# Experts on tokens sorted by expert: 84 gathered blocks of 128 rows instead of all 16 experts on all tokens

## The chip, the cores and the metric

The kernel runs on one core of one Trainium2 chip. The metric is the time of one execution on the device in microseconds (us); the median of three timed runs is given, and one further execution was recorded by the hardware profiler. Everything is float32. The engines are TensorE (PE; PEld is its weight load), VectorE (DVE), ScalarE (ACT), GpSimd (POOL) and SyncE (SP), which only issues transfers.

## The reference

The layer takes 2048 tokens of 256 channels. It returns x + attention(xn) + experts(xn), where xn is the layer norm of x.

```
# attention: a gated delta rule, 16 heads of 128 x 128 state, token by token
Sk = St @ kt;  err = Sk - vt
St = a[..., None] * St - (b * err)[..., None] * kt
ot = St @ qt                      # then norm per head, gate, Wo
# experts: 16 of width 448, the best 4 per token
logits = xf @ gate_inp.T
topv, topi = top_k(logits, 4);  w = softmax(topv)
dense_w = zeros(n, 16).at[arange(n)[:, None], topi].set(w)
u = einsum('nc,ehc->neh', xf, W_up);  g = einsum('nc,ehc->neh', xf, W_gate)
y = einsum('neh,ech,ne->nc', silu(g) * u, W_down, dense_w)
```

q, k and v come from projections with a causal convolution of four taps and a silu; a, b and an output gate from projections with a sigmoid.

## The kernel before

Four stages follow each other. Each is a block of instructions for all engines, and a block ends for all engines together.

1. norm_phase (L112) loads x, the constants and, on SyncE's queue, the five projection weights (10.5 MB). It makes xn, beta and the router's logits (tile dense), and stores betas. SyncE waits for that store at the end.
2. projection_phase (L248) projects and convolves, and writes k, q, v, a and the gate to the DRAM tensor spill. Its transfers are the rows spill<-st.
3. recurrence_phase (L435) solves the recurrence in 64 chunks of 32 tokens (m = 0 to 63) for all 16 heads, and works through the experts in the gaps. This is the longest stage.
4. output_phase (L1276) norms and gates the recurrence's output in 16 tiles of 128 tokens, multiplies by Wo (L1385) and adds to yacc (L1438), which starts as x and has collected the experts' results.

A chunk of the recurrence goes like this. TensorE makes the products of keys and queries with each other (gram_heads, L860) and with the state (L945). VectorE solves a triangular system over the 32 tokens: four leaves of eight tokens, each seven dependent pairs of a product into tmp and an addition into z (the function leaf, through the helpers at L1134 and L1137). After a leaf VectorE writes uc. TensorE transposes it (level_turn, L907), ScalarE copies it to uts, and TensorE multiplies it with a matrix of gram products (level_sum, L922); VectorE scales the sum and adds it to z. There are three such levels. A fourth turn (uc of 512 columns) goes into the state update: state sums on TensorE (L975), additions into state on VectorE, transposes of z, us and the state (L984 to L1000) and last the sums over short distances (L1015). GpSimd prepares decay products one chunk ahead (prepare), makes kb (L773), then us after the fourth uc (L837, L839), and the product at L844.

The gram products of chunk m + 1 go out to DRAM and are scattered there into block diagonals by small transfers on SyncE's queue (grams_of, L661), then read back to leafm, gram, grams and kqd. VectorE multiplies leafm by decay (leaf_matrix) late in chunk m, just after the fourth uc.

Experts run as eight pairs (the outer loop, a hardware loop of 8 turns) by four token blocks of 512 (two chunks each). In each unit (pair, token block) there are seven tiles of 128 hidden columns and eight output tiles of 128 tokens, so a chunk has four slots, in which the function experts places, at fixed points of each engine's program, TensorE's gate and up matmuls (L874), ScalarE's silu (L1048), VectorE's product (hT), TensorE's down matmuls (L895) and VectorE's scaled addition into yacc (L1153). Slot 0 stands ahead of the first level's turn, slots 1 to 3 behind the level sums. All 16 experts are computed for all tokens; the scalar from dense is zero where an expert was not chosen. Three outputs of a unit are carried into the next. The weights of a pair (wu, wg, wd) are loaded from SyncE's queue in the last token block of the pair before. On TensorE the wait for the first down weights (wd_in) stands ahead of the first gram_heads.

The function routing (L592) runs on VectorE at the start of the stage: ranks of the 16 logits by pairwise comparison, the weights of the best four, and their order by pair in dense.

Within one engine the order is the order of the program text. Between engines it is set by semaphores; Counted holds one and at(r, j) gives the value after j events of round r. Each engine's expert instructions stand in its program between the steps of the chunk, so an expert instruction that waits holds up the chunk's next step on that engine.

## Time and profile before

| | |
|---|---|
| timed runs | 4007.76, 4016.65, 4022.7 us; median 4016.65 |
| profiled execution | 4024.88 us, span 4023.1 us |
| mean granted TensorE clock | 0.906 |
| TensorE busy | 3461.4 us, 86% |
| VectorE busy | 2979.1 us, 74% |
| ScalarE, GpSimd busy | 1485.6 us, 37%; 1681.9 us, 42% |
| DMA | 425.38 MB, mean 106 GB/s |
| stages from the timeline | norm to 50, projection to 634, recurrence to 3778, output to the end |

The span is the time from the first to the last recorded instruction; the profiled execution's own time has 1.8 us more around it. Busy shares are means over four stages of different kinds.
### The profile page before, as it was taken

The numbers are of one execution on the slowest core, as the hardware profiler recorded it, in microseconds if no ns is written. First come the engines' busy times: TensorE is split into PE (matmuls) and PEld (weight loads), VectorE is DVE, ScalarE is ACT, GpSimd is POOL, SyncE is SP. The second block draws the span as 40 slices with busy tenths as digits, with TensorE's granted clock in tenths as the row PEclk, the third lists the DMA queues.
The fourth block names the chain that finished last, engine by engine and source line by source line (L and its number), as shares of the span: only waits on it lengthen the run. The fifth ranks groups of instructions, "written<-read, shape, count | busy, mean of one in ns | idle before, by whom it ended". The sixth has DMA issues, their size and how long they took to land. (4 is left out here: it accounts for less than half of the span.)

```text
span 4023.1 us, 61641 instructions
## 1 busy us (share of the span) xinstructions
PE 3461.4 (86%) x15400; PEld 2283.6 (57%) x15400; DVE 2979.1 (74%) x7648; ACT 1485.6 (37%) x3290; POOL 1681.9 (42%) x2545
## 2 busy tenths in 40 slices
PE   8999992888888888888888888888888888888899
PEld 6888882555555555555555555555555555555466
DVE  5888886777777777777777777777778777777544
ACT  4666661233232323322323223323323332323465
POOL 2555554444444444444444444444444444444100
PEclk8999995988898889888888898889889888988899
DMA  6444444333333333333333332333333333332443
GB/s 235 150 156 156 156 156 162 84 86 90 101 83 78 88 96 82 83 97 96 78 92 103 88 78 78 101 85 81 91 100 85 80 96 101 83 78 78 152 160 106
DMA packets 508835, 425.38 MB, mean 106 GB/s; under 512 B 249280, under 2 KB 438208, under 8 KB 498880
## 3 DMA queue, kind: packets, MB, share of 16 engines
q1 hardware_dynamic: 480112, 317.96, 26.7%
q10 hardware_dynamic: 28368, 103.56, 9.2%
q8 instruction: 117, 1.92, 0.2%
q14 instruction: 238, 1.95, 0.2%
HBM read 300.25 MB, written 125.38 MB: 106 GB/s over the span
## 5 line engine op out<-in xcount | busy, mean ns | idle before, releaser
L1137 DVE TENSOR_TENSOR z<-z,tmp 128x112 f32<-128x112 f32 (+8 forms) x1984 | 669.6, 338 | 66.5 <-DVE tmp L1134 5.8
L895 PE MATMUL bank<-wd,hT 128*128 128x256 f32 (+1 forms) x2072 | 540.9, 393 | 2.0 <-DVE yacc L1153 2.0
L874 PE MATMUL bank<-xn,wg 128*128 128x512 f32 x896 | 542.1, 737 | 0.0
L837 POOL TENSOR_TENSOR tmpq<-z,suf 128x256 f32<-128x256 f32 x64 | 47.5, 742 | 1170.9 <-DVE uc L1134 1170.9
L399 DVE SCALAR_TENSOR_TENSOR st<-bank,cw,st 128x256 f32<-128x256 f32 x1152 | 463.1, 476 | 95.9 <-ACT st L365 95.9
L1134 DVE TENSOR_TENSOR tmp<-leafm,z 128x112 f32<-128x112 f32 (+6 forms) x1792 | 492.8, 275 | 55.0
L895 PEld LDWEIGHTS bank<-wd,hT 128*128 128x128 f32 (+1 forms) x2072 | 367.9, 188 | 220.3 <-issue 188.7
L874 PE MATMUL bank<-xn,wu 128*128 128x512 f32 x896 | 423.5, 594 | 0.0
L1048 ACT ACTIVATE hT<-bank 128x512 f32<-128x512 f32 x224 | 133.7, 597 | 766.6 <-PE bank L874 739.8
L1029 ACT COPY uts<-bank 128x128 f32<-128x128 f32 (+2 forms) x320 | 112.8, 373 | 736.3 <-PE bank L907 460.2
L907 PE MATMUL bank<-cst,uc 128*128 128x128 f32 x512 | 113.3, 303 | 292.2 <-DVE uc L1134 292.1
L330 PE MATMUL bank<-xn,w 128*128 x1536 | 359.3, 383 | 1.7 <-DVEq L385 1.7
L975 PE MATMUL bank<-kn,tmp 128*128 128x512 f32 x512 | 304.6, 726 | 55.5 <-ACT tmp L1029 55.5
L874 PEld LDWEIGHTS bank<-xn,wg 128*128 128x128 f32 x896 | 225.4, 258 | 191.9 <-issue 169.5
L420 POOL TENSOR_TENSOR st<-st,sg 128x768 f32<-128x768 f32 x129 | 233.4, 1809 | 241.1 <-ACT sg L354 232.0
L1057 ACT ACTIVATE state<-state,tot 128x128 f32<-128x128 f32 x1024 | 319.8, 391 | 0.0
L330 PEld LDWEIGHTS bank<-xn,w 128*128 128x128 f32 x1536 | 291.9, 190 | 47.2 <-issue 1.8
L922 PE MATMUL bank<-gram,uts 128*128 128x256 f32 x512 | 237.1, 584 | 87.8 <-ACT uts L1029 73.4
L874 PEld LDWEIGHTS bank<-xn,wu 128*128 128x128 f32 x896 | 172.2, 192 | 229.2 <-issue 229.2
L1137 DVE TENSOR_TENSOR state<-state,bank 128x512 f32<-128x512 f32 x256 | 176.1, 688 | 165.7 <-PE bank L975 162.9
L907 PEld LDWEIGHTS bank<-cst,uc 128*128 128x128 f32 x512 | 57.8, 141 | 403.8 <-DVE uc L1134 382.9
L791 POOL TENSOR_TENSOR decay<-decay,inb 128x64 f32<-128x64 f32 (+5 forms) x390 | 248.0, 636 | 54.7 <-DVE leafm L1134 18.0
(130 smaller groups left out, 5913.3 us busy)
## 6 DMA issues: line engine op xcount, KB each, us to landing
spill<-st SPq DMA_DIRECT2D x136, 640.0 KB, 6.1
inb<-spill ACTq DMA_DIRECT2D x66, 1024.0 KB, 6.9
leafm<-leaf_dram SPq DMA_DIRECT2D x65, 896.0 KB
gram<-g_dram SPq DMA_DIRECT2D x130, 256.0 KB, 5.7
grams<-gq_dram SPq DMA_DIRECT2D x65, 384.0 KB
nb<-betas ACTq DMA_DIRECT2D x66, 256.0 KB, 7.5
kqd<-kqd_dram SPq DMA_DIRECT2D x65, 256.0 KB
ospill<-ob ACTq DMA_DIRECT2D x65, 256.0 KB, 3.1
```

The source lines that it names most:

```text
L330: mm = pe.matmul(taps_ps[h % 2][i], w3[i][:, k, cols], xn3[:, k, bass.ds(b * BLK, HALO + BLK)], start=(k == 0), stop=(k == KT - 1))
L399: ins = dve.scalar_tensor_tensor(out=acc, in0=taps_ps[h % 2][i][:, tap:tap + BLK].rearrange("p (c t) -> p c t", c=CPP), scalar=cw[:, w0:w0 ...
L420: pool.tensor_tensor(kqv, kqv, sg3[h % 2], ALU.mult).then_inc(silu_done.sem, 1)
L791: ins = pool.tensor_tensor(column(decay, j)[:, :, 1:], column(decay, j + 1), al[:, :, j + 1:j + 2].broadcast_to([P, NM, n]), ALU.mult)
L874: mm = pe.matmul(bank[:], wt[:, (slot * KT + k) * P:(slot * KT + k + 1) * P], xn3[:, k, bass.ds(b * TB + HALO, TB)], start=(k == 0), stop= ...
L895: mm = pe.matmul(output_bank[j][:, 0:HID], htile(t)[lo:hi, tok:tok + P], wd[lo:hi, t * HID:(t + 1) * HID], start=(i == 0), stop=(i == len( ...
L907: mm = pe.transpose(bank_t[:, g * P:(g + 1) * P], src[:, g * P:(g + 1) * P], ident)
L922: mm = pe.matmul(bank_c[:, g * 256:(g + 1) * 256].rearrange("p (x n) -> p x n", x=2), ut[:, g * P:(g + 1) * P], block, start=True, stop=True)
L975: pe.matmul(bank_z[g % 2][:], utc[:, g * P:(g + 1) * P], kn[:, g * 512:(g + 1) * 512], start=True, stop=True).then_inc(s_mm.sem, 1)
L1057: ins = act.activation(own, own, ACT.Identity, scale=tot[c][:, h:h + 1])
L1134: return dve.tensor_tensor(o, x, y, ALU.mult)
L1137: return dve.tensor_tensor(o, x, y, ALU.add)
```

## The change

The experts are no longer computed for all tokens. Routing now finds for each token its four experts (max, max_index), and for each of the 8192 (token, choice) pairs a row number in a list that is sorted by expert and padded to blocks of 128 rows: counts per expert by a matmul over all partitions, the number of blocks per expert, their starting rows, and a running count over the 16 tiles of tokens. The row numbers stay in slots, the weights in share. From the block starts comes, for each of 84 blocks (and a few spare ones), the expert that it belongs to, as row indices widx into the new weight tensor wE (rows of 2816 numbers, 11,264 bytes: gate, up and down of one expert for one partition).

Two new DRAM tensors hold the sorted rows: xs (11,392 rows of 256, input) and ys (10,880 rows, output). In the norm stage SyncE clears xs with zeros from one row, and waits for that at the end of the stage. At the head of the recurrence TensorE turns xn back to token rows (32 transposes, eight copies by ScalarE into xtok). In the first eight chunks GpSimd scatters xtok to xs: 64 indirect transfers of 128 rows of 1 KB, eight per chunk. These chunks hold no expert work. After them ScalarE waits for all scatters and loads the first three blocks.

The other 56 chunks (a hardware loop of 7 turns of eight chunks) hold 84 blocks, three in every two chunks. The places of the slots are the same, now called windows 0 to 7 of a pair of chunks. A block is loaded by ScalarE's queue (128 KB), transposed by TensorE (block_turn) and copied (xgT); gate and up are computed in two halves of 8 matmuls of 128 columns (block_up), with a silu of 256 columns on ScalarE and a product of 256 columns on VectorE for each; block_down has 4 matmuls of 256 columns; ScalarE copies the result and stores it to ys. GpSimd gathers the weights of each block by an indirect transfer of 128 rows (gather), three per pair of chunks: two in the even chunk, one in the odd. It does so between its wait for the block_down that frees a buffer and us; the wait stands ahead of kb (beta_k). VectorE no longer adds into yacc here. SyncE loads no expert weights, and the wait for wd ahead of gram_heads is gone.

In the output stage GpSimd gathers for each tile of 128 tokens its four rows per token from ys (64 indirect transfers of 128 rows of 1 KB), and VectorE adds them to yacc with four scaled additions of 256 columns, each waiting for the one before, after its wait for the tile's product with Wo.

```diff
@@ norm_phase, sync
+            sp.dma_start(xs.rearrange("(p n) c -> p n c", p=P),
+                         zrow[:].unsqueeze(1).broadcast_to([P, ROWS // P, HID])).then_inc(xs_clear, 16)
             sp.wait_ge(negated, NB4)
...
             sp.wait_ge(beta_out, 16)
+            sp.wait_ge(xs_clear, 16)
@@ recurrence_phase, gpsimd
+            def gather(i, index):
+                pool.indirect_dma_start(wbuf[i], None, wE, bass.IndirectOffsetOnAxis(ap=index, axis=0)
+                                        ).then_inc(w_in[i], 16)
+            def scatter(t):
+                for r in range(TOPK):
+                    j = t * TOPK + r
+                    pool.indirect_dma_start(xs, bass.IndirectOffsetOnAxis(ap=slots[:, j:j + 1], axis=0),
+                                            xtok[:, t * HID:(t + 1) * HID], None).then_inc(scat_in, 16)
...
+                prepare(m + 1, 1 - c, n + c)
+                pool.wait_ge(ktr_mm.sem, ktr_mm.at(m, 1))
+                if q is not None:
+                    pool.wait_ge(idx_cp.sem, idx_cp.at(q, b + 1))
+                    pool.wait_ge(y_mm.sem, y_mm.at(q, b * PER + 2 + c))
+                beta_k(c, n + 1)
+                if q is not None:
+                    if c == 0:
+                        gather(2, wcur[:, b * PER:b * PER + 1])
+                        gather(0, wcur[:, b * PER + 1:b * PER + 2])
+                    else:
+                        gather(1, wcur[:, b * PER + 2:b * PER + 3])
+                else:
...
+                    for t in (2 * m, 2 * m + 1):
+                        scatter(t)
@@ recurrence_phase, tensor
-            pe.wait_ge(wd_in[1], 16)
             gram_heads(0, 0)
...
+            def experts(m, q, b, c, slot):
+                if q is None:
+                    return
+                window = 4 * c + slot
+                if window in (0, 5):
+                    pe.wait_ge(cs_used.sem, cs_used.at(m, 0))
+                if window == 0:
+                    block_down(q, b - 1, 2)
+                    block_up(q, b, 0, 0)
+                elif window in (1, 4):
+                    block_up(q, b, 0 if window == 1 else 1, 1)
+                elif window in (2, 5):
+                    block_turn(q, b, 1 if window == 2 else 2)
+                    block_down(q, b, 0 if window == 2 else 1)
+                elif window in (3, 6):
+                    block_up(q, b, 1 if window == 3 else 2, 0)
+                else:
+                    block_up(q, b, 2, 1)
+                    block_turn(q, b, 0)
@@ recurrence_phase, vector
-                        if slot < FT:
-                            dve.wait_ge(silu_done.sem, silu_done.at(n, slot + 1))
-                            mul(htile(slot), htile(slot), bank_up[:]).then_inc(h_done.sem, 1)
-                        for j in SLOT_OUTPUTS[slot]:
-                            output(n, j)
+                        at = {0: (0, 0), 1: (0, 1), 3: (1, 0), 4: (1, 1), 6: (2, 0), 7: (2, 1)}
+                        if q is not None and 4 * c + slot in at:
+                            i, half = at[4 * c + slot]
+                            dve.wait_ge(silu_done.sem, silu_done.at(q, 2 * (b * PER + i) + half + 1))
+                            mul(hcols(half), hcols(half), (bank_up if half else bank_gate)[0:FP, 256:512]
+                                ).then_inc(h_done.sem, 1)
@@ output_phase, vector
                 acc = yacc[:, bass.ds(t * HID, HID)]
+                dve.wait_ge(yg_in[x], (t - x) * 32 + 64)
+                for r in range(TOPK):
+                    dve.scalar_tensor_tensor(out=acc, in0=yg[x][:, r * HID:(r + 1) * HID],
+                                             scalar=share[:, bass.ds(t * TOPK + r, 1)], in1=acc, op0=ALU.mult,
+                                             op1=ALU.add).then_inc(summed.sem, 1)
+                    dve.wait_ge(summed.sem, summed.at(t, r + 1))
@@ output_phase, gpsimd
+                for r in range(TOPK):
+                    j = t * TOPK + r
+                    pool.indirect_dma_start(yg[x][:, r * HID:(r + 1) * HID], None, ys,
+                                            bass.IndirectOffsetOnAxis(ap=slots[:, j:j + 1], axis=0)
+                                            ).then_inc(yg_in[x], 16)
```

## Rows read from the trace of the kernel before

**Rows 1.** Busy time by windows: window, length, each engine's busy (records), clock, DMA, GB/s
```profile
700.00:3500.00 2800.00, 2382.93 (x10809) 1476.51 (x10808) 2137.82 (x5671) 846.82 (x2065) 1222.02 (x2047) 0.90 0.33 89
3800.00:4000.00 200.00, 200.00 (x676) 125.93 (x674) 87.24 (x130) 135.90 (x198) 0.00 (x0) 1.00 0.46 150
```
**Rows 2.** Waits, 700 to 3500: who waited for whom, us, times, longest
```profile
PE bank L907 <- DVE uc L1134: 267.2, 170, 2.7
DVE tmp L1134 <- PE bank L922: 215.9, 175, 2.4
```
**Rows 3.** Groups by form, 700 to 3500: count, busy us, mean ns, idle before
```profile
L874 PE MATMUL bank<-xn,wg 128*128 128x512 f32 x816 | 491.9, 735 | 0.0
L874 PE MATMUL bank<-xn,wu 128*128 128x512 f32 x818 | 386.7, 594 | 0.0
L895 PE MATMUL bank<-wd,hT 128*128 128x256 f32 x1398 | 342.5, 381 | 0.0
...
L1134 DVE TENSOR_TENSOR hT<-hT,bank 128x512 f32<-128x512 f32 x204 | 138.7, 680 | 3.8 <-ACT hT L1048 3.4
...
L1153 DVE SCALAR_TENSOR_TENSOR yacc<-bank,dense,yacc 128x256 f32<-128x256 f32 x233 | 109.0, 478 | 23.3 <-PE bank L895 22.6
```
**Rows 4.** Timeline of one chunk: start, duration, instruction, idle before and releaser
```profile
2016.76 0.29 DVE L1134 TENSOR_TENSOR uc<-z,suf 128x128 f32<-128x128 f32 x1
...
2019.06 0.29 DVE L1134 TENSOR_TENSOR tmp<-bank,pre 128x128 f32<-128x128 f32 x1 [0.78 <-PE bank L922]
...
2023.52 0.69 DVE L1134 TENSOR_TENSOR uc<-z,sufc 128x512 f32<-128x512 f32 x1
...
2024.29 0.74 POOL L837 TENSOR_TENSOR tmpq<-z,suf 128x256 f32<-128x256 f32 x1 [18.31 <-DVE uc L1134]
...
2027.09 0.69 DVE L1137 TENSOR_TENSOR state<-state,bank 128x512 f32<-128x512 f32 x1 [0.16 <-PE bank L975]
...
2032.51 1.50 PE L1015 MATMUL bank<-grams,uts 128*128 128x128 f32 x12
```
**Rows 5.** Windows, end of the norm stage and spill stores of the next
```profile
40.00:50.00 10.00, 9.24 (x44) 9.13 (x44) 0.42 (x1) 0.00 (x0) 0.00 (x0) 0.50 0.07 14
70.00:80.00 10.00, 10.00 (x48) 8.69 (x47) 7.97 (x20) 7.20 (x15) 6.07 (x6) 1.00 1.09 383
```
**Rows 6.** Timeline, head of the recurrence
```profile
658.66 1.08 PE L860 MATMUL bank<-inb,kb 128*32 128x64 f32 x32 [47.48 <-DMA wd<-wdT_dram]
...
686.67 2.03 DVE L1134 TENSOR_TENSOR leafm<-leafm,decay 128x1792 f32<-128x1792 f32 x1 [1.04 <-DMA leafm<-leaf_dram]
```
**Rows 7.** Timeline, state sums of two chunks
```profile
2025.78 2.97 PE L975 MATMUL bank<-kn,tmp 128*128 128x512 f32 x4 [0.86 <-ACT tmp L1029]
...
2271.28 1.95 PE L975 MATMUL bank<-kn,tmp 128*128 128x512 f32 x4 [0.95 <-ACT tmp L1029]
```
**Rows 8.** Timeline, leafm in five chunks, and TensorE after a jump of the loop
```profile
2168.05 2.19 DVE L1134 TENSOR_TENSOR leafm<-leafm,decay 128x1792 f32<-128x1792 f32 x1
...
2215.97 2.02 DVE L1134 TENSOR_TENSOR leafm<-leafm,decay 128x1792 f32<-128x1792 f32 x1
...
2228.81 1.08 PE L860 MATMUL bank<-inb,kb 128*32 128x64 f32 x32 [2.87 <-issue]
2229.82 7.09 PE L945 MATMUL bank<-inb,stateT 128*128 128x64 f32 x32
...
2270.13 2.19 DVE L1134 TENSOR_TENSOR leafm<-leafm,decay 128x1792 f32<-128x1792 f32 x1
...
2317.31 2.02 DVE L1134 TENSOR_TENSOR leafm<-leafm,decay 128x1792 f32<-128x1792 f32 x1
...
2362.70 2.18 DVE L1134 TENSOR_TENSOR leafm<-leafm,decay 128x1792 f32<-128x1792 f32 x1
```
**Rows 9.** Timeline, the 80-column addition beside GpSimd and without it
```profile
2004.88 1.19 DVE L1137 TENSOR_TENSOR z<-z,tmp 128x80 f32<-128x80 f32 x1
...
2014.38 0.24 DVE L1137 TENSOR_TENSOR z<-z,tmp 128x80 f32<-128x80 f32 x1
```

More of the change, by code:

```diff
@@ L33 @@
 F = 448
[L34 to L38 removed]
+FT = 4
+FP = F // FT
+PAIRS = 8
+NTB = 4
 CH = 32
@@ L432, in _, with recurrence_phase @@
             finish(NR, 0, 1, HH - 1)
-def recurrence_phase(nc, ps, spill, ospill, betas, wupT, wgT, wdT, xn3, yacc, ident, dense, onesd, ties):
+def recurrence_phase(nc, ps, spill, ospill, betas, xs, ys, wE, xn, xn3, cst, ident, iota, pidx, dense, ones, onesd,
+                     slots, share):
     bank_z = ps[0:2]
@@ L624, in routing, with rows_of @@
-            link(dve.tensor_tensor(ties, ident, onesd[:], ALU.subtract))
-            link(dve.tensor_scalar(chosen, rank, float(TOPK), None, ALU.is_lt))
+            def rows_of(ap, e=E):
+                return ap.rearrange("p (n e) -> p n e", e=e)
+            tiles = range(TT)
+            for t in tiles:
+                ins = dve.max(vals[:, t * 8:t * 8 + 8], dense[:, t * E:(t + 1) * E])
+            link(ins)
+            for t in tiles:
+                ins = dve.max_index(found[:, t * 8:t * 8 + 8], vals[:, t * 8:t * 8 + 8], dense[:, t * E:(t + 1) * E])
@@ new lines, in block_down @@
+            def block_down(q, b, i):
+                j = b * PER + i
+                pe.wait_ge(ye_cp.sem, ye_cp.at(q, j + 1))
+                pe.wait_ge(h_done.sem, h_done.at(q, 2 * j + 2))
+                for f in range(FT):
+                    lo = KT * 2 * F + f * HID
+                    mm = pe.matmul(bank_y[:, 0:HID], hT[0:FP, f * P:(f + 1) * P], wbuf[i][0:FP, lo:lo + HID],
+                                   start=(f == 0), stop=(f == FT - 1))
+                mm.then_inc(y_mm.sem, 1)
@@ L927, in _, with chunk @@
             pe.wait_ge(in_done[0], 16)
-            pe.wait_ge(wd_in[1], 16)
             gram_heads(0, 0)
+            pe.wait_ge(count_rows, 1)
+            pe.matmul(bank_y[:, 0:E], upper, rows, start=True, stop=True)
+            pe.matmul(bank_y[:, E:2 * E], ones[:], rows, start=True, stop=True).then_inc(count_mm, 1)
+            for i in range(TT // 2):
+                if i >= 2:
+                    pe.wait_ge(xt_done, i - 1)
+                for x in range(4):
+                    t, k = 2 * i + x // 2, x % 2
+                    mm = pe.transpose((bank_up if i % 2 else bank_gate)[:, x * P:(x + 1) * P],
+                                      xn3[:, k, HALO + t * P:HALO + (t + 1) * P], ident)
+                mm.then_inc(xt_mm, 1)
+            pe.wait_ge(xt_done, TT // 2)
             pe.wait_ge(cleared, 1)
-            with pe.Fori(0, PAIRS) as p:
-              for b in range(NTB):
-                n = p * NTB + b
-                for c in range(2):
+            def chunk(p, q, b, c):
+                    n = p * NTB + b
                     m = n * 2 + c
@@ L1073, in _ @@
             gram_copy(0)
+            for s in y_out:
+                act.sem_inc(s.sem, s.per)
+            for i in range(TT // 2):
+                act.wait_ge(xt_mm, i + 1)
+                copy(xtok[:, i * 512:(i + 1) * 512], (bank_up if i % 2 else bank_gate)[:]).then_inc(xt_done, 1)
             act.activation(uts[:, 0:1], ident[:, 0:1], ACT.Silu).then_inc(table_in, 1)
@@ L1078, in _, with chunk @@
             act.wait_ge(zeroed, 48)
-            with act.Fori(0, PAIRS) as p:
-              for b in range(NTB):
-                n = p * NTB + b
-                for c in range(2):
+            def chunk(p, q, b, c):
+                    n = p * NTB + b
                     m = n * 2 + c
@@ L1162, in _, with chunk @@
             leaf_matrix(0, 0, 0)
-            with dve.Fori(0, PAIRS) as p:
-              for b in range(NTB):
-                n = p * NTB + b
-                for c in range(2):
+            def chunk(p, q, b, c):
+                    n = p * NTB + b
                     m = n * 2 + c
@@ L1271, in _, with output_phase @@
                     assert marks[0] == DVE_STEPS, marks[0]
-            for j in range(CARRY):
-                output(PAIRS * NTB, j)
-def output_phase(nc, ps, spill, ospill, woT, yacc, lns, eps, centre, onesd, out):
+            for b in range(NTB):
+                for c in range(2):
+                    chunk(0, None, b, c)
+            with dve.Fori(0, PAIRS - 1) as q:
+                for b in range(NTB):
+                    for c in range(2):
+                        chunk(q + 1, q, b, c)
+def output_phase(nc, ps, spill, ospill, ys, woT, yacc, lns, eps, centre, onesd, slots, share, out):
     with ExitStack() as ctx:
@@ L1298, in output_phase @@
         on = two("on", HT)
+        yg = two("yg", TOPK * HID)
+        yg_in = [ctx.enter_context(nc.semaphore(f"yg_in{x}")) for x in range(2)]
+        summed = counted("summed", TOPK)
         wo_in = ctx.enter_context(nc.semaphore("wo_in"))
```

438 lines of the change are left out of this document (260 added, 178 removed).

## The prediction

> **What bounds the kernel now.** I read the windows by stage first, then the grouped instructions and waits of the recurrence, then the timeline of single chunks. In the recurrence (700 to 3500 us) TensorE is busy 2383 of 2800 us and VectorE 2138 of 2800 [rows 1], so the shares alone would name TensorE. The waits say otherwise. TensorE waits for VectorE's uc 170 times, 267 us in all, and VectorE waits for the level sums of L922 175 times, 216 us in all, 1.23 us each [rows 2]. One serial chain runs: VectorE solves eight tokens, hands uc to TensorE (turn L907, copy by ScalarE, sum L922), and takes the sum back. TensorE's experts (L874, L895) fill the stretches in which VectorE solves.
>
> The expert groups take 491.9 + 386.7 + 342.5 = 1221 us of TensorE in 58 chunks of 32 tokens, 21 us per chunk, and the 64-row quarter of L895 comes on top [rows 3]: some 24. On VectorE they are the products hT (0.68 us, 3.5 per chunk) and the sums into yacc (0.48 us, 4 per chunk), 138.7 + 109.0 = 248 us, 4.3 us per chunk [rows 3]. Where do these lie? In the timeline, uc starts at 2016.76, then one product and one sum run, and VectorE still idles 0.78 us until the level sum at 2019.06. The last turn starts at 2023.52 (0.69 us); two sums (2 x 0.48, [rows 3]) and the leafm product (2.02, [rows 8]) fill it almost to the state addition at 2027.09, before which VectorE idles 0.16 us [rows 4]. So VectorE's expert work lies inside round trips that end on TensorE's result. Taking it out lengthens the idle time and moves nothing. That decides my forecast: a large cut in expert work off the chain.
>
> **The change, stage by stage.** All terms are against the profiled execution, 4024.9 us for a span of 4023.1; the median of the three timed runs, 4016.65, lies 8.2 us lower.
>
> Norm stage. A clear of xs is added: 11392 rows of 1 KB, 11.67 MB, on SyncE's queue behind the projection weights, and the stage's closing barrier waits for it. DMA engines are nearly idle (0.07 busy) between 40 and 50 us, so the clear starts near 40. The spill stores of the next stage have rows of 1 KB too and run at 383 GB/s [rows 5]: 11.67 MB / 383 GB/s = 30.5 us, plus some 2 us of landing, ends near 72, while VectorE finished the stage at 49.7 by its last copy, which leaves about 22 us. Bounds: 5 (it starts among the weights) and 60 (half that rate). I take +22.
>
> Head of the recurrence. The first gram matmul no longer waits for the wd load (47.48 us idle, until 658.66), and leafm, which follows from it through the scatters, released VectorE at 686.67 [rows 6]. The expert weight loads vanish. Routing, from 634.9 to 676.9 in the timeline, is rewritten: 32 small max operations, some 25 operations of 0.3 to 1.2 us, 15 chained adds; from rows of similar width I count 35 us beside the 42 us before. The memset of hT shrinks from 3584 to 512 columns, about -2.5, and one of 1024 columns is added, about +0.9. Sum: -10, bounds -20 and +10. The 32 transposes and eight copies of xtok run on engines idle here.
>
> Chunks, TensorE and clock. An expert block costs 2 transposes, 16 matmuls of 128 columns (32 records; L1015 ran 12 of this size in 1.50 us, 0.125 each at full clock [rows 4]) and 4 of 256 columns (8 records; the 0.26 us per record of L895 at full clock): 0.3 + 4.0 + 2.1 = 6.4 us. With 1.5 blocks per chunk that is 9.6 us at 2.4 GHz, about 19 at 1.2, where some 24 were. It is hidden in the solves at either level: a half block (16 records, 2 us full, 4 us half) in a solve of five to eight us. VectorE needs three products of 256 columns per chunk, inside the turns as before. The price is the clock. Already now the granted clock averages 0.90 [rows 1], between the levels 0.5 (1.2 GHz) and 1.0 (2.4 GHz), so TensorE spends a fifth of the time at the lower; at the last turn the two state sums take 2.97 us, and in a chunk that kept 2.4 GHz there 1.95 us [rows 7]. The chunk that followed such a stretch took 45.39 us (leafm to leafm), an ordinary one 47.92 [rows 8]. So the low stretches cost 2.5 us per chunk. With several times the idle time on TensorE, the low stretches join up: level 2 all low (+0.3), the last turn low from its start (+0.5 to 0.8), level 3 no longer queued behind expert matmuls (-0.2). I take +0.8 per chunk, 64 chunks: +51. Bounds: -2.5 per chunk (always full) and +6.2, from the length of the chunk whose state product ran low (below).
>
> The Trainium skill (TensorE: Matmul & The Clock Gate, "What's actually happening") says that the throttled clock is the default and that activity releases it; it speaks against thinning out TensorE's work. The trace agrees: after 2.87 us idle at a loop jump the state product ran at the lower level [rows 8].
>
> Chunks, GpSimd. Each chunk pair gains three indirect gathers of 128 rows of 11 KB (1.44 MB each, 84 in the loop), the first eight chunks 64 scatters of 1 KB rows. No row of before shows an indirect transfer. GpSimd is idle 18.31 us before its next work on the chain at 2024.29 [rows 4]. In an even chunk it will now wait for the block's down matmuls (near 2016), do kb (1.3) and issue two gathers before that point: 6.9 us for both. Behind it queue the us products of L837, for which TensorE and the output sums wait. Eight scatters have 18 us per chunk. While GpSimd works beside it, VectorE slows: the same 80-column addition took 1.19 us beside it and 0.24 alone [rows 9]. A gather may cost VectorE from nothing to that 0.95 us. It reads only an index column, so I take 0.15, 148 times: +22 (0 to 140).
>
> By the Trainium skill (SBUF — State Buffer, "Who interferes with whom"), a VectorE instruction with two SBUF inputs contends with a GpSimd one that reads SBUF, not with one that only writes; descriptor writing would then cost VectorE nothing. By that rule this term would be 0 and the time 4083.
>
> The gathers' bytes, 4.3 MB per two chunks, fall largely between the leafm load and the next gram store, where DMA engines have nothing; at 383 GB/s a pair needs 7.5 us. Cost 0; were leafm late by as much, +7.5 us per two chunks.
>
> Loop and hand-over. After the first eight chunks TensorE waits for the scatters, a block load and a transpose: +4. Every eighth chunk now takes 54.16 us, because TensorE resumes 2.87 us late at the loop's jump and the state product L945 runs at 1.2 GHz in 7.09 us [rows 8]. The five rows of leafm give 54.16 + 47.18 + 45.39 = 146.7 for three chunks, 3 over three ordinary ones. One jump fewer: -3. ScalarE's copies, loads and stores of blocks fit into its 70% idle share.
>
> Output stage. TensorE is busy 200 of 200 us there, VectorE 87 [rows 1]. A tile has 48 records of TensorE, and 676 of them took 200 us: 14.2 us per tile. In each VectorE gains four scaled adds (4 x 0.48, [rows 3]) and GpSimd four gathers: hidden, unless a gather takes over 3.5 us. The last tile's adds are not: +2.
>
> Sum: 22 - 10 + 51 + 22 + 4 - 3 + 2 = +88; 4024.9 + 88 = 4113 profiled, less 8.2: 4105 by the median.
>
> **Rivals.**
> Nothing moves in the chunks: clock as patchy as now, gathers free. Only the fixed terms stay, +15: 4032. For it: expert work stays spread over every solve, and at 1.2 GHz it lasts nearly as long as before. Against it: the eight chunks without any.
> Faster: short bursts leave TensorE free at each turn and the clock holds at 2.4 GHz. Level 3 loses its queueing, and chunks come to the 45.4 of rows 8 for most of the run, say -1.9 on average: -122 + 15 = 3910. It decides once the saving per chunk passes 0.25 us. For it: the clean chunk exists. Against it: it existed beside some 24 us of filling.
> GpSimd late: a gather takes 4 to 5 us. Two exceed 6.9 us by 1.1 to 3.1 in 28 chunks, eight scatters 18 us by 14 to 22 in 8 chunks, four output gathers 14.2 us by 1.8 to 5.8 in 16 tiles: 31 + 112 + 29 = 172, up to 87 + 176 + 93 = 356, on top of the forecast. Near 4300. For it: rows of 11 KB; against it: nothing either way in the trace.
> Clock low through the state product in every chunk: +6.2 x 64 = 397, with the fixed terms and gathers 4450. Against it: the state sums before it are dense and raised the clock in every ordinary chunk.
> That too many rows fall to one expert for 84 blocks changes no time, since the count is fixed.
>
> **Chances.** Forecast 0.50 (its own range 4045 to 4170), nothing moves 0.15, faster 0.17, GpSimd late 0.12, low clock 0.06. A change under 0.5% (20 us) can't be told from none. Faster by more than 0.5%: the faster rival, 0.17, and a little, 0.01. Within: 0.12 out of nothing moves. The rest, 0.70, is slower. For eight in ten I go from 3960 to 4300: most of the fast rival and all of the low clock lie outside.
>
> **What would show it.** The norm stage ending near 72 us. The first leafm product ten us closer to the stage's start. Chunk length leafm to leafm in the loop 48 to 49.5, with VectorE's waits for L922 and L975 longer than 1.23 us though TensorE is idle for half the chunk. PEclk near 0.7 to 0.8 in the recurrence. GpSimd's gathers 1 to 2 us each. I am wrong if VectorE's wait per turn shrinks, if chunks fall under 47, if GpSimd releases L984 late, or if the state product runs in 7 us in ordinary chunks.

## The result and the profile after

The changed kernel takes 4091.5 us (median of 4 runs, 4090.3 to 4093.1) where the kernel before takes 4019.1 (4 runs): a ratio of 1.0185, 95% interval 1.0164 to 1.0207. It is slower beyond the noise, by close to 2%. Forecast were 4105 us and slower; the difference of the two medians is 72 us, that of the two profiled spans 4088.5 - 4023.1 = 65.4 us.

The profile page of the changed kernel, its busy times, the granted clock in tenths (40 slices of 102 us) and the queue of the indirect transfers (packets, MB, share of the DMA engines):

```profile
PE 2875.1 (70%) x15110; PEld 2230.3 (55%) x15110; DVE 2803.3 (69%) x7409; ACT 1485.0 (36%) x3412; POOL 1907.1 (47%) x2788
...
PEclk7999996666677777777777777777777777777899
...
q0 software_dynamic: 18528, 140.79, 11.2%
```

Windows of the changed kernel: the norm stage's last part, the eight chunks that have no expert work, the loop, and the output stage (window, length, busy of PE, PEld, DVE, ACT, POOL with records, granted clock, DMA share, GB/s):

```profile
40.00:60.00 20.00, 7.38 (x55) 7.27 (x54) 0.42 (x1) 0.00 (x0) 0.00 (x0) 0.61 1.09 386
720.00:1080.00 360.00, 155.25 (x891) 101.19 (x891) 241.44 (x678) 91.38 (x238) 213.18 (x314) 0.63 0.36 106
1080.00:3500.00 2420.00, 1647.69 (x9312) 1287.88 (x9312) 1668.27 (x4565) 725.86 (x1869) 1122.61 (x1822) 0.75 0.48 133
3824.00:4088.00 264.00, 241.30 (x822) 151.57 (x822) 137.21 (x222) 158.21 (x232) 65.26 (x67) 0.97 0.53 177
```

Against the 2383 of 2800 us at 0.90 of [rows 1], TensorE is now busy 155 of 360 and 1648 of 2420 us. Its busy share fell from 85% to 65%, and the time rose. The windows show what fell beside it: the granted clock is 0.63 and 0.75. That this is the cause is shown by the experiments, not by the windows. Four points of the timeline split the 65.4 us: the first product of the projection stage (read from the timeline, 50.98 us before), the first leafm product ([rows 6], 686.67), the last one (3758.81) and the end.

| stretch | before | after | difference |
|---|---|---|---|
| start to first projection product | 51.0 | 74.5 | +23.6 |
| to the first leafm product | 635.7 | 627.9 | -7.8 |
| to the last leafm product (64 chunks) | 3072.1 | 3122.4 | +50.3 |
| to the end | 264.3 | 263.6 | -0.7 |

Two of these differences hide two parts each. In the stretch before the first leafm product, VectorE is ready 13 us earlier in its stage than before, and then waits for the transfer that fills leafm. In the last stretch the output stage itself, from its first product (3784.60 before, 3847.46 after), is 2.5 us longer, and the rest of the last chunk ahead of it 3.2 us shorter. The head of the recurrence after, and the ends of both output stages (before, after):

```profile
702.47 2.02 DVE L1310 TENSOR_TENSOR leafm<-leafm,decay 128x1792 f32<-128x1792 f32 x1 [5.66 <-DMA leafm<-leaf_dram]
```
```profile
4020.54 0.42 DVE L1438 TENSOR_TENSOR yacc<-yacc,bank 128x256 f32<-128x256 f32 x1 [6.95 <-PE bank L1385]
```
```profile
4083.89 2.05 DVE L1615 SCALAR_TENSOR_TENSOR yacc<-yg,share,yacc 128x256 f32<-128x256 f32 x4 [4.87 <-PE bank L1560]
```

The 50.3 us of the chunks are not spread evenly either (leafm to leafm):

| chunks | before | after | difference in all |
|---|---|---|---|
| the first eight | 372.2 | 377.5 | +5.3 |
| the six behind a jump of the loop after, with the one at the hand-over, and the same seven before | 53.4 each | 55.7 each | +16.1 |
| the other 49 | 47.5 each | 48.1 each | +28.9 |

The timeline of one loop chunk after, with its last turn (start, duration, instruction, idle before it and who ended it), and the waits of 720 to 3500 us (us in all, times, longest):

```profile
2006.51 1.00 POOL L853 DMA_INDIRECT wblk<-wE_dram,wcur  x1 [0.16 <-issue]
2006.78 0.21 DVE L1313 TENSOR_TENSOR z<-z,tmp 128x48 f32<-128x48 f32 x1
...
2013.74 0.21 DVE L1313 TENSOR_TENSOR z<-z,tmp 128x48 f32<-128x48 f32 x1
...
2014.88 0.69 DVE L1310 TENSOR_TENSOR uc<-z,sufc 128x512 f32<-128x512 f32 x1
...
2015.65 2.78 POOL L895 TENSOR_TENSOR tmpq<-z,suf 128x256 f32<-128x256 f32 x1 [6.91 <-DVE uc L1310]
2015.82 2.02 DVE L1310 TENSOR_TENSOR leafm<-leafm,decay 128x1792 f32<-128x1792 f32 x1
...
2017.15 3.59 PE L1078 MATMUL bank<-kn,tmp 128*128 128x512 f32 x4 [0.86 <-ACT tmp L1145]
...
2019.07 0.69 DVE L1313 TENSOR_TENSOR state<-state,bank 128x512 f32<-128x512 f32 x1 [1.23 <-PE bank L1078]
```
```profile
PE bank L1000 <- DVE uc L1310: 823.3, 227, 7.8
...
DVE tmp L1310 <- PE bank L1015: 385.7, 170, 3.4
```

TensorE now waits 823 us for VectorE's uc, three times the 267 of [rows 2]. VectorE waits 385.7 / 170 = 2.27 us for the level sum where it waited 1.23, and idles 1.23 us ahead of the state addition where it idled 0.16 [rows 4]. Most of this growth is not a later answer: the expert products and sums that filled these stretches on VectorE are gone. What counts is the time from the end of uc to the first instruction that uses the answer. Worked out from VectorE's timeline, as a mean of the last 56 chunks, the first turn went from 1.92 to 2.06 us, the second from 3.05 to 3.39, the third from 2.29 to 1.96, the last from 2.86 to 3.55. That is 0.84 us a chunk, and these 56 chunks are 0.80 us longer on average. At the last turn the first two state sums take 3.59 us against the 2.97 and 1.95 of [rows 7].

GpSimd is not late: its 6.91 us of idle time ahead of L895 end on uc, not on its own gathers. That L895 takes 2.78 us where L837 took 0.74 [rows 4] is a change of order: the leafm product, which now comes sooner after uc, runs beside the first of the two us products instead of the second. Together the two took 3.2 us before and take 3.5 now.

### The profile page after: what moved, and what is told of

It is laid out like the page before. It is cut to its first block and busy times, and to the rows that moved or that the text cites. A ratio compares the mean times of both kernels' runs of the same rounds, so it can differ in the third digit from the quotient of the medians.

```text
span 4088.5 us, 59748 instructions
## 1 busy us (share of the span) xinstructions
PE 2875.1 (70%) x15110; PEld 2230.3 (55%) x15110; DVE 2803.3 (69%) x7409; ACT 1485.0 (36%) x3412; POOL 1907.1 (47%) x2788
## 5 line engine op out<-in xcount | busy, mean ns | idle before, releaser
L1000 PE MATMUL bank<-cst,uc 128*128 128x128 f32 x512 | 149.0, 383 | 923.2 <-DVE uc L1310 923.2
L895 POOL TENSOR_TENSOR tmpq<-z,suf 128x256 f32<-128x256 f32 x64 | 175.3, 2739 | 727.4 <-DVE uc L1310 727.4
L957 PEld LDWEIGHTS bank<-xn,wblk 128*112 128x112 f32 x2688 | 467.4, 247 | 21.7
L957 PE MATMUL bank<-xn,wblk 128*112 128x128 f32 x2688 | 471.0, 350 | 0.0
L1078 PE MATMUL bank<-kn,tmp 128*128 128x512 f32 x512 | 347.2, 816 | 53.8 <-ACT tmp L1145 53.8
L1310 DVE TENSOR_TENSOR tmp<-bank,pre 128x128 f32<-128x128 f32 (+1 forms) x192 | 64.6, 336 | 435.1 <-PE bank L1015 435.1
L1048 PE MATMUL bank<-inb,stateT 128*128 128x64 f32 x2048 | 267.5, 294 | 0.0
L1048 PEld LDWEIGHTS bank<-inb,stateT 128*128 128x128 f32 x2048 | 258.4, 208 | 6.4 <-issue 1.2
L382 ACT ACTIVATE st<-bank,chs,cw 128x256 f32<-128x256 f32 x384 | 189.0, 561 | 185.4 <-PE bank L347 185.4
L1145 ACT COPY kn<-bank 32x512 f32<-32x512 f32 x256 | 147.8, 577 | 268.9 <-PE bank L1056 264.2
```

The costliest lines, as they stand in the source:

```text
L957: mm = pe.matmul(bank[0:FP, (2 * x + f) * P:(2 * x + f + 1) * P], wbuf[i][:, lo:lo + FP], xgT[:, k * P:(k + 1) * P], start=(k == 0), stop= ...
L1048: mm = pe.matmul(bank_z[h // 8][:, (h % 8) * 64:(h % 8 + 1) * 64].rearrange("p (x t) -> p x t", x=2), stT[:, h * D:(h + 1) * D], kq3(c)[:, ...
L1078: pe.matmul(bank_z[g % 2][:], utc[:, g * P:(g + 1) * P], kn[:, g * 512:(g + 1) * 512], start=True, stop=True).then_inc(s_mm.sem, 1)
L1145: return act.copy(dst, src)
L1310: return dve.tensor_tensor(o, x, y, ALU.mult)
```

## Experiments

Times are medians of 4 runs; the ratios are to the kernel before as it ran beside them (medians 4016.9 to 4017.6 us). "Chunk" is the time from first to last leafm product divided by 64, from the profiled run of each kernel.

### 1. Idle products for TensorE (e1_fill)

```diff
+            def fill(m, q, c, slot, none, some):
+                bank = (bank_gate if c and q is not None else bank_up) if slot == 0 else bank_z[0]
...
+                for _ in range(none if q is None else some):
+                    pe.matmul(bank[:, 0:256], onesd[:], cst[:, 0:256], start=True, stop=True)
...
                     experts(m, q, b, c, 0)
+                    fill(m, q, c, 0, 8, 3)    # behind slots 1 to 3: (12, 7), (8, 3), (7, 3)
```

> The changed kernel plus work that is of no use: after each turn's expert slot TensorE multiplies a constant 256 columns wide into a bank that nobody reads, 35 times in each of the first eight chunks and 16 times in each later one, at places where it waits for VectorE. Nothing is left out. Theory A (the clock is the price in the chunks: with less expert work TensorE is granted 0.63 of full speed in the first eight chunks and 0.75 later, and every turn that waits for its product pays for it): the granted clock of the recurrence rises to 0.9 or more, the last turn's reply falls from 3.55 us to the 2.86 us of before or less, and the stretch from the first chunk to the last shortens by at least the 50 us that it had gained, so 4040 us or less; 3950 is possible, since at full clock the turns are shorter than those of before. Rival B (the 50 us are gathers, scatters and the sums on VectorE): the clock may rise, the time stays at 4091 or gets longer by the added work, at most 5 us either way.

Measured: 3911.5 us, ratio to the kernel before 0.973 (0.970 to 0.976). The kernel does more and is 180 us faster than without, at a mean clock of 0.909 instead of 0.785. Windows of this kernel (columns as above):

```profile
720.00:1060.00 340.00, 263.77 (x1469) 204.76 (x1468) 249.43 (x687) 94.99 (x245) 220.12 (x325) 0.92 0.42 120
1060.00:3500.00 2440.00, 1897.15 (x11647) 1524.22 (x11647) 1785.06 (x4894) 773.61 (x1998) 1197.52 (x1951) 0.90 0.51 139
```

Theory A holds for the cause, and the time came out below the 3950 it called possible. One of its figures was missed: the last turn's answer in the loop did not fall to 2.86. The chunk is 45.98 us (48.79 without), the last turn's answer comes after 3.02 us in the loop and 2.55 in the first eight chunks (3.96 without), where seven chunks in a row take 44.4 us. The gathers, scatters and VectorE's sums are all still there, so rival B falls. The mean clock is not the whole account: the kernel before has chunks of 48.0 us at the same 0.90. Its third turn, ahead of which TensorE has expert products to finish, is answered after 2.29 us, here after 1.58.

### 2. No gathers, no scatters (e3_no_indirect)

```diff
-                pool.indirect_dma_start(wbuf[i], None, wE, bass.IndirectOffsetOnAxis(ap=index, axis=0)
-                                        ).then_inc(w_in[i], 16)
+                pool.sem_inc(w_in[i], 16)       # in the loop; each buffer is loaded once at the head
...
-                    for t in (2 * m, 2 * m + 1):
-                        scatter(t)
+                    for _ in range(2 * TOPK):
+                        pool.sem_inc(scat_in, 16)
```

> The changed kernel without the gathers of weights in the loop (the three buffers are loaded once, at its head) and without the 64 scatters of the first eight chunks; the semaphores are counted up in their place, so order and all other work stay. Left out: the blocks then all use three experts' weights, and the sorted rows stay at zero. Theory A, as forecast (GpSimd's gathers and scatters cost 22 us of the recurrence): 4069 plus or minus 5. Rival B (GpSimd is waited for by nobody in these chunks and the memory has room, so the 50 us are the clock alone): 4086 to 4092, and the chunk lengths of both parts stay.

Measured: 4089.9 us, ratio 1.0177 (1.0160 to 1.0194), 1.6 us under the changed kernel. Its loop window:

```profile
1080.00:3500.00 2420.00, 1652.51 (x9345) 1292.89 (x9343) 1665.38 (x4566) 725.97 (x1870) 1049.56 (x1749) 0.75 0.34 88
```

GpSimd has 73 us less to do, the memory moves 88 GB/s instead of 133, and the 64 chunks take 3122.6 us against 3122.4. Rival B holds: neither gathers nor scatters cost the recurrence anything.

### 3. No expert work at all (e4_before_noexp)

```diff
             def experts(p, n, b, slot):
+                return
...
             def output(p, n, j):
+                return
```
(The same on ScalarE, VectorE and in the weight loads of each pair, with the waits on them. The kernel leaves out the experts' part of the result.)

> The kernel before with all expert work left out of its chunks (products, activations, weight loads of each pair, output of experts); the recurrence is whole. It asks whether taking work from TensorE pays at all. Theory A (each chunk is a chain of turns between TensorE and VectorE that the expert products only fill): the chunks do not get shorter, they get longer by what a lower clock costs, 0.5 to 2 us each, so that the stretch from first to last chunk is 3100 to 3200 us against 3072, at a granted clock under 0.7. Rival B (TensorE's busy time bounds the chunks): they get shorter by the expert products, some 24 us each, and the whole falls below 2700 us.

Measured: 4107.3 us, ratio 1.0226 (1.0209 to 1.0243); 3155.6 us for the chunks, 49.31 each. Window and waits:

```profile
1060.00:3500.00 2440.00, 1073.99 (x6181) 711.73 (x6181) 1600.67 (x4435) 614.49 (x1578) 1021.37 (x1716) 0.63 0.30 79
```
```profile
PE bank L905 <- DVE uc L1130: 1236.0, 198, 7.8
```

Taking away all 24 us of expert work per chunk makes each chunk 1.3 us longer, at a clock of 0.63. Theory A holds: TensorE's busy time was not what bounded the chunks.

### 4. The clear awaited later (e2_late_clear)

```diff
             sp.dma_start(betas...).then_inc(beta_out, 16)
             sp.wait_ge(beta_out, 16)
-            sp.wait_ge(xs_clear, 16)
...
             sp.wait_ge(out_done.sem, out_done.at(NR + 1, 0))    # end of the projection stage
+            sp.wait_ge(xs_clear, 16)
```

> The changed kernel with one wait moved: the clear of the sorted token array is issued where it was, but waited for at the end of the projection stage instead of ahead of it. Theory A (the norm stage is 23.6 us longer because the barrier at its end waits for the clear, which is the last transfer to land): the first projection product returns from 74.5 to about 51 us and the whole is 20 to 23 us shorter, 4069 to 4072. Rival B (the bytes themselves, which the other loads of this stage share, set its end, or the projections then read slower beside the clear): less than half of it comes back, 4080 to 4091.

Measured: 4092.0 us, ratio 1.0186 (1.0169 to 1.0203): nothing came back, and the first projection product still returned at 74.62 us. The transfers of its first 80 us show what I had missed (KB, median us from issue to landing):

```profile
xs<-zrow SPq DMA_DIRECT2D x1, 11392.0 KB, 55.6
...
betas<-nbh SPq DMA_DIRECT2D x1, 132.0 KB, 34.4
```

The store of the betas, 132 KB, is issued behind the clear on the same queue and is awaited by the same barrier. The clear is issued at 15.7 us and the betas at 38.8, so they land at 71 and 73 us. Theory A missed. The time is what rival B had, but not for its reason: neither the wait on the clear nor other loads set the end, but the place of a small store behind the clear.

### 5. Betas ahead of the clear (e5_fill_clear)

```diff
-            sp.dma_start(xs..., zrow...).then_inc(xs_clear, 16)
             sp.wait_ge(negated, NB4)
             sp.dma_start(betas...).then_inc(beta_out, 16)
+            sp.dma_start(xs..., zrow...).then_inc(xs_clear, 16)
             sp.wait_ge(beta_out, 16)
```
(On top of experiments 1 and 4.)

> The kernel with the idle products (35 and 16 a chunk) and, in the norm stage, the clear issued behind the store of the betas, with its wait at the end of the projection stage. Moving the wait alone gave nothing back: the store of 132 KB, issued behind the clear, landed 34.4 us after its issue and was itself what the stage's end waited for. Theory A (the betas wait in the queue behind the clear's packets): issued ahead of it they land within 8 us, the first projection product returns from 74 to 47 to 53 us, and the whole is 15 to 23 us shorter than with the idle products alone, 3888 to 3897. Rival B (the first stores of the projection stage now stand behind the clear, and the projections wait for their tile): the first product is early but the later ones stall by the same amount, and the whole stays within 5 us of 3911.

Measured: 3906.0 us, ratio 0.9729 (0.9713 to 0.9745), 5.5 under experiment 1, which is less than the spread of either kernel's runs. Transfers up to 90 us, and the projection products of the timeline:

```profile
xs<-zrow SPq DMA_DIRECT2D x1, 11392.0 KB, 37.7
...
spill<-st SPq DMA_DIRECT2D x2, 1280.0 KB, 19.5
...
betas<-nbh SPq DMA_DIRECT2D x1, 132.0 KB, 3.9
```
```profile
47.63 5.54 PE L347 MATMUL bank<-xn,w 128*128 x12 [1.64 <-DVEq L402]
...
91.09 4.46 PE L347 MATMUL bank<-xn,w 128*128 x12 [18.63 <-DVE st L416]
```

The betas land in 3.9 us and the first product starts at 47.6, as A says. But the next stores of the queue now stand behind the clear (19.5 us instead of 5.9), and TensorE idles 18.63 us for a tile, which is rival B. The first chunk begins only 6.3 us earlier. Theory A is right on the betas and wrong on the whole.

### 6. The clear in pieces (e9_fill_pieces)

```diff
+                if x:
+                    clear(bass.ds(b * STEP, STEP), STEP)    # 1408 KB behind each second round's stores
```

> The kernel with the idle products (35 and 16 a chunk) and the clear cut into 17 pieces, one behind the stores of each second round of the projection stage, awaited at its end. Issued whole behind the betas it had let the first product start at 47.6 us, but the third round then waited 18.6 us for its tile behind the clear, and the first chunk began only 6.3 us earlier. Theory A (it is the one long transfer in the queue that delays, and the projection stage has room for its 11.4 MB: its transfers take about half of its time): the first product starts at about 50 us, no round waits, the first chunk begins at 677 to 684 us instead of 702.6, the whole is 18 to 25 us shorter than with the idle products alone, 3886 to 3893. Rival B (the bytes cost the stage about as much wherever they are): 3905 to 3915.

Measured: 3890.8 us, ratio 0.9693 (0.9675 to 0.9711), 20.6 under experiment 1. The projection stage from 75 to 600 us:

```profile
75.00:600.00 525.00, 525.00 (x2414) 455.55 (x2414) 437.04 (x1088) 356.17 (x725) 292.20 (x241) 1.00 0.52 174
```

TensorE is busy without a gap beside the pieces. The first chunk begins at 677.6 us, 25 earlier than at experiment 1. This is theory A.

### 7. More and fewer idle products (e7_fill_half, e8_fill_more, e10_aim_pieces)

The edit is that of experiment 1 with other counts behind the four slots: e7 4, 6, 4, 4 in the first eight chunks and 0, 4, 0, 0 later; e8 8, 14, 9, 9 and 4, 10, 4, 5; e10, with the clear in pieces, 8, 12, 8, 7 as in experiment 1 and then

```diff
-                    fill(m, q, c, 0, 8, 3)
+                    fill(m, q, c, 0, 8, 11 if c else 5)    # behind slots 1 to 3: 7 or 9, 3 or 5, 5
```

> The changed kernel with about half of the idle products in the first eight chunks (4, 6, 4 and 4 after the four slots) and in the later chunks only 4, all after the second slot. Theory A (time follows the granted clock): the clock lies between the 0.63 and 0.75 of the changed kernel and the 0.92 and 0.90 of the full amount, and the first eight chunks and the later ones shorten by a part of their 4 and 3 us in about that proportion; whole 3950 to 4060. Rival B (a few products are enough, since what counts is that the engine is not left idle in its longest wait): the full gain, 3900 to 3930.

> The changed kernel with more idle products: 8, 14, 9 and 9 in the first eight chunks and 4, 10, 4 and 5 in the later ones. Theory A (at a granted clock of 0.90 some is still to be had, above all in the chunk behind each jump of the loop, 52 us against 44.4): the clock of the later chunks rises to 0.93 or more and the whole falls by another 5 to 25 us, to 3886 to 3906. Rival B (the room in the slots is used up, and a product more delays the turn's own): the clock rises and the time goes up by 5 to 40 us, to 3916 to 3950.

> As the run with the clear in pieces, with the idle products of the later chunks put where the trace still shows TensorE waiting 2 to 3.8 us: 5, 9, 5 and 5 in the even chunks and 11, 7, 3 and 5 in the odd ones, against 3, 7, 3 and 3. Theory A (time follows the clock as long as no product of a turn is made late): the clock of the later chunks rises from 0.90 to 0.94 or more and the recurrence shortens by a further 10 to 30 us against the run with pieces alone. Rival B (the added products are done at half speed wherever the clock is low, there they fill the turns and delay them, as with the larger amount before): the same time or up to 20 us more.

| kernel | idle products per later chunk | clock, later chunks | chunk, us | whole, us (ratio, interval) |
|---|---|---|---|---|
| changed | 0 | 0.75 | 48.79 | 4091.5 (1.0185, 1.0164 to 1.0207) |
| e7 | 4 | 0.80 | 47.89 | 4036.3 (1.0048, 1.0032 to 1.0065) |
| e1 | 16 | 0.90 | 45.98 | 3911.5 (0.9731, 0.9701 to 0.9760) |
| e9, clear in pieces | 16 | 0.90 | 45.93 | 3890.8 (0.9693, 0.9675 to 0.9711) |
| e8 | 23 | 0.90 | 46.33 | 3932.1 (0.9784, 0.9768 to 0.9801) |
| e10, clear in pieces | 24 and 26 | 0.94 | 45.83 | 3876.3 (0.9652, 0.9625 to 0.9678) |

Between 0 and 16 products, at the same places in the same kernel, the time follows the clock (e7: theory A). Above that the place decides. Seven more per chunk at the old places (e8) left the clock at 0.90 and cost 0.35 us a chunk: neither theory in full, since B also expected a higher clock, but its price of 5 to 40 us is what came. Of the 22.4 us by which its chunks are longer than those of e1, 16.0 lie in the seven chunks at the hand-over and behind the jumps (54.2 us each against 51.9), each of which opens with a state product of 6.9 to 7.1 us against 3.8 in an ordinary chunk. Eight to ten more where TensorE still stood idle for 2 to 3.8 us (e10) raised it to 0.94 and gave 14.5 us against experiment 6; only 6.3 of them are seen in the profiled recurrences (2939.4 to 2933.1), because three of its first eight chunks, whose code is the same, took 46.5 to 47.9 us instead of 44.4 in that execution. The intervals of the two runs overlap a little, so the size of that gain is not settled.

### 8. The same in the kernel before (e6_before_fill, e11_before_fill2, e12_before_fill3)

```diff
                     experts(p, n, b, 4 * c + 1)
+                    fill(7)    # e11: 5, e12: 3
...
                     experts(p, n, b, 4 * c + 3)
+                    fill(3)    # e11: 2, e12: 1
```

> The kernel before with idle products of 256 columns where TensorE has room in its chunks: 7 after the second turn's expert slot, 3 after the fourth's, none in the other two. Nothing is left out. It asks how much of what the idle products gave is owed to the clock alone, and how much to room that only the changed kernel has. Theory A (before, the slots are nearly full: its clock is 0.89, a product of a turn often finds the engine busy, and only the 2.5 us a chunk of the low clock can be had): the recurrence shortens by 0 to 60 us, the whole is 3960 to 4020. Rival B (any kernel of this form gains the same 106 us): 3900 to 3930.

> The kernel before with 5 and 2 idle products instead of 7 and 3. With 7 and 3 its clock is 0.98 and TensorE no longer waits ahead of two of the four turns. Theory A (the products now delay those turns a little): 3868 to 3880 at a clock of 0.95 or more. Rival B (each product counts for the clock): 3885 to 3930 at a clock of 0.91 to 0.95.

> The kernel before with 3 and 1 idle products instead of 5 and 2, which took it from 4017 to 3830 us at a clock of 0.97 (7 and 3 gave 3882 at the same clock). Theory A (what counts is the clock: with less work it falls off 0.97, and the low clock is paid for in every chunk): clock 0.91 to 0.95, 3860 to 3960. Rival B (what counts is how late the turns' own products come, and the clock is already carried by the expert products with little added): clock 0.96 or more and 3815 to 3830.

Measured: 3881.7 us (ratio 0.9662, 0.9646 to 0.9678), 3830.0 (0.9540, 0.9524 to 0.9557) and 3816.7 us (ratio 0.9493, 0.9477 to 0.9510). Window of the last one:

```profile
1060.00:3500.00 2440.00, 2124.95 (x10516) 1334.20 (x10515) 1992.18 (x5300) 789.42 (x1925) 1137.15 (x1900) 0.98 0.35 94
```

For e6 I had forecast at most 60 us under the kernel before, and 106 by its rival; e6 gave 136, e11 187 and e12 200. For e11 I had forecast 3868 at the least, so both of its theories missed too: the clock held as its theory A said, but the delay that it called small was worth 52 us. In the window of the loop all three run at 0.98, so between them the clock explains nothing, and theory A of the last run falls: its rival B came. What differs is how late TensorE comes to a turn. Timeline of TensorE in e6 (7 and 3) and in e12 (3 and 1), the second turn of a chunk:

```profile
2359.45 3.29 PE L902 MATMUL bank<-xn,onesd 128*128 128x256 f32 x14
2362.58 0.38 PE L911 MATMUL bank<-cst,uc 128*128 128x128 f32 x2
```
```profile
2316.76 1.56 PE L902 MATMUL bank<-xn,onesd 128*128 128x256 f32 x6
...
2319.47 0.44 PE L911 MATMUL bank<-cst,uc 128*128 128x128 f32 x2 [1.15 <-DVE uc L1140]
```

With seven products TensorE goes from them into the turn without a gap, so uc waited for it; with three it is the engine that waits, 1.15 us. On average of the last 56 chunks the second turn's answer came after 3.22 us and 2.25 us, a difference as large as the 0.97 us by which the chunks differ (45.79 and 44.82).

e12 is the best kernel of this study: 200 us under the kernel before, 275 under the changed one.

## Why the prediction came out as it did

The forecast rested on one mechanism, a chain of turns that expert work does not lie on and that slows with TensorE's clock. Experiments 1 and 3 show it from both sides: adding useless work speeds the chunks up, taking all expert work out slows them down. By its own steps:

- **Norm stage, +22.** Measured +23.6. The size was right, the reason only half: the barrier would have waited as long without a wait on the clear, because the betas' store was queued behind it (experiment 4).
- **Head, -10.** Measured -7.8. The size was near, the path was not. The items listed add to -8.6, and routing took 31 us, not 35, so VectorE was ready 13 us earlier within the stage; but the transfer of leafm was not, and VectorE waited 5.66 us for it.
- **Clock in the chunks, +51; hand-over +4; jumps -3.** Together 52 against a measured 50.3. By turns it is 0.84 us a chunk where 0.8 stood: level 2 +0.34 (+0.3 forecast), the last turn +0.69 (+0.5 to 0.8), level 3 -0.33 (-0.2), and the first turn +0.14, which the forecast did not have. That the total fits so well is in part luck. The 49 ordinary chunks of the loop grew by 0.6 us each, 10 us less than forecast, while the seven at the hand-over and behind the jumps grew by 16.1 us where 7 times 0.8 and the +1 of the last two terms, 6.6, stood. A jump is not one price: it costs 8.0 us over an ordinary chunk after, 5.9 before, 4.5 in e12.
- **GpSimd's gathers and scatters, +22.** This is the step that failed. It was a guess of 0.15 us each between 0 and 0.95, and experiment 2 measured 0. A gather takes GpSimd 0.94 to 1.00 us to issue, and the addition of 48 columns that ran on VectorE meanwhile took 0.21 us, as much as the same one at 2013.74 without GpSimd's issue beside it; worked out from the timeline of the loop (1080 to 3500 us), no instruction of the solve that ran beside a gather and nothing else of GpSimd took over 0.08 us more than its like alone. The Trainium skill (SBUF — State Buffer, "Who interferes with whom") makes the shared port the only contention between the two engines; by the reading given in the prediction the term was 0 and the time 4083, and experiment 2 agrees on the term.
- **Output stage, +2.** Right in size: 2.5 us, of which the last tile's four adds, which stand behind the last product with Wo, are 2.05. The stretch of the table that holds it shows -0.7 since the end of the last chunk ahead of it became 3.2 us shorter, which I had not forecast and did not take apart.

Sum of the terms +88, measured +65 between the profiled spans: 22 of the 23 us are the gathers; the errors of the other terms (+1.6, +2.2, -1.7 and -2.7) cancel but for 0.6. The forecast stood only 13.5 above the measured median, since the 8.2 us taken off for the profiled execution of before had no counterpart after (4090.3 profiled, 4091.5 median).

Of what the prediction named as signs, the end of the norm stage, loop chunks of 48 to 49.5 us (48.1 on average between the jumps, single ones from 47.3), a loop clock of 0.7 to 0.8 and gathers of about 1 us came; the first eight chunks went to a lower clock, 0.63. The state product did not run at 1.2 GHz in ordinary chunks.

The rival that ended faster had 3910 us, and with idle products to hold the clock (e1) the changed kernel took 3911.5, at 0.90; its condition failed, not its price. Too small was what I took the low clock to cost the kernel before: the 2.5 us between an ordinary chunk and one clean one [rows 8] were not all that could be had. At 0.98 the kernel before has chunks of 44.8 us on average against 48.0, and seven of the first eight chunks after, with no expert work but idle products (e1), take 44.4: the same as those of e12 with its full expert work (43.8 to 44.6). The clocks are not equal there, 0.92 and 0.98, but with idle products in both kernels, the chunks without any expert work are no shorter than those with all of it. In the loop the changed kernel stays 1.0 us a chunk behind (e10 45.8, e12 44.8), at 0.94 against 0.98. Whether that is the clock alone or the block's transposes and gathers beside it was not taken apart.

## What to carry to other kernels

Read the waits and the granted clock before you cut work: work in the gaps of a chain is not its price, and taking it away can be one. If TensorE stands on a chain, idles and is granted less than 1.0, try a few idle products in the gaps, ending well before the next item of the chain; count them down until the engine waits again, and watch that the clock holds, as it did in e12 with four a chunk and did not in e7. A long transfer belongs behind every small one that something waits for, and in pieces where others follow it on the queue.

## What was unexpected of the hardware

- Four products of 256 columns a chunk, 2.2 us of TensorE in 45 (L902 in e12: 121.0 us for 438 records, eight records a chunk), moved the mean clock of the kernel before from 0.906 to 0.973 and its time by 5%. The same four in the changed kernel's chunks (e7) moved the loop's clock from 0.75 to 0.80. The Trainium skill (TensorE: Matmul & The Clock Gate, "What's actually happening") states that the throttled clock is the default; the runs agree: of one kernel's loop the granted clock was 0.63 without its expert work (e4), 0.89 with it and 0.98 with a little idle work on top (e12).
- A small transfer waits for a large one ahead of it on its queue: 132 KB took 33.2 us behind 11.4 MB (after) and 3.9 us ahead of it (e5). Most of the 33.2 us passed in the issue itself, which kept SyncE for 26.4 us.
- An indirect gather of 128 rows of 11 KB kept GpSimd for 1.00 us only and landed 10.4 us (median) after its issue; 64 scatters of 1 KB rows in eight chunks could not be seen in the time (377.5 us with them, 377.7 without).
- Behind a jump of the loop TensorE mostly runs at 1.2 GHz at first (in the changed kernel the state product took 6.0 to 7.1 us there and 3.8 in ordinary chunks), and that chunk was longer than the others in every kernel here, by 4 us (e7) to 9 us (e8) on average.
